# Moving the last stage of a mixture-of-experts layer into the expert loop, and changing the order of the tiles

## What was changed

1. **Order of tiles.** After the first 13, a tile belongs to a token group and an expert: all tiles whose rows begin in group 0's share, expert by expert, then group 1's, and so on. `MT` stays 113. `tiles_until(g)` is a bound worked out beforehand: after so many tiles, all rows of groups up to `g` are done (36, 46, 58, 59, 73, 87, 101, 113).
2. **Last stage in the loop.** The 49 row tiles form 27 units of one or two (`UN`): 22 with two, 5 with one. Each has a tile number `at`: 40, 43, 50, 53, 56, 62, 65, then every third tile to 104, then 106, 108, 110, 112, and 117, 119, 121 for the last three. The engines' loops run to 133 (`TURNS`). In iteration `at` SP loads the unit's rows of `ys` (512 KB); at `at+2` ACT makes the normalised rows again from `x`; at `at+3` DVE does `mix` (two weighted additions for each row tile, statistics) and POOL `add_beta`; at `at+4` ACT the root; at `at+5` DVE `scales`; at `at+6` ACT `hat`; at `at+7` DVE `finish_rows`; at `at+9` SP stores (256 KB).
3. **Weights.** The softmax weights are made once, for all tokens (L-numbers of `share_of`, `ratio_of`, `keep`, `base_of` go). A result row is product + `b2`, without a weight. PE no longer adds anything.
4. **Row extras.** `xs` has 259 columns and not 261; in place of the second load of the whole rows, SP loads their last three numbers (12 bytes for each row).
5. **Relu** is all ACT's. `kept_ready` is gone from SP's waits. `turn_x(1)` comes ahead of the routing of the last group, and `prefix(NDG - 1)` on PE comes after `up(1)`, not `up(0)`. The tile table is made in three steps with three small PE steps between them (tiles 2, 4, 6).

```diff
+UN, _at = [], 0
+for _g, (_t, _n) in enumerate(DG):
+    for _j in range(0, _n, 2):
+        _at = max(tiles_until(_g) + 4, _at + (3 if _g < 6 else 2))
+        UN.append((_g, _t + _j, min(2, _n - _j), _at))
...
# SP
-                    sp.dma_start(X3[:, t % XBUFS, :], xs[ds(row, P), :]).then_inc(x3_in[t % XBUFS], 16)
+                    sp.dma_start(X3[:, t % XBUFS, :], xs[ds(row, P), C:XW]).then_inc(x3_in[t % XBUFS], 16)
...
+                def load_y(i):
+                    g, t, n, at = UN[i]
+                    u, full = i % YBUFS, n if i < NU - 1 else n - 1
+                    for b in range(OBUFS):
+                        sp.wait_ge(o_sent[b], 16 * len(range(b, tiles_until(g), OBUFS)))
+                    if i >= YBUFS:
+                        sp.wait_ge(var4, i - YBUFS + 1)
+                    sp.dma_start(y_two[u][:, 0:full]..., ys[2 * t * P:2 * (t + full) * P, :]...).then_inc(y_in[u], 16)
...
                         sp.wait_ge(x_turned, t + 1)
-                        sp.wait_ge(kept_ready, t + 1)
                         sp.wait_ge(home_ready, t + 1)
...
                         load(t + XBUFS)
+                    for i in due(t, 0):
+                        load_y(i)
+                    for i in due(t, 9):
+                        store(i)
# ACT
-                    for j in range(4 if t < SOLO else 3):
+                    for j in range(4):
...
+                    if t == 8:
+                        act.wait_ge(gap_ready, 1)
+                        act.activation(wex[:, :], wex[:, :], ACT.Exp).then_inc(ratio_ready, 1)
+                        act.activation(warm[:, 1:2], ones1[:, :], ACT.Sqrt)
+                    for i in due(t, 6):
+                        hat(i)
+                    for i in due(t, 4):
+                        root4(i)
+                    for i in due(t, 2):
+                        bring_back(i)
# POOL
+                for t in range(TURNS):
+                    if t < MT:
+                        send(t)
+                    for i in due(t, 3):
+                        add_beta(i)
# PE
-                    if t == 0:
+                    if t == 1:
                         prefix(NDG - 1)
# DVE
+                def out_of(t, e):
...
+                    nc.vector.tensor_tensor(O3[o], PS[:, 6 * u, 0:C], b2_bc[:, ds(e, 1), :]..., ALU.add).then_inc(o_ready, 1)
+                def mix(i):
+                    g, t, n, at = UN[i]
+                    y, z, u = y_two[i % YBUFS], z_row[i % ZBUFS], i % 2
+                    dve.wait_ge(y_in[i % YBUFS], y_loads(i))
+                    dve.wait_ge(xn_back, i + 1)
+                    for k in range(2):
+                        for j in range(n):
+                            ins = nc.vector.scalar_tensor_tensor(z[:, j, :], y[:, j, k, :], wsm[k][:, t + j:t + j + 1], z[:, j, :], ALU.mult, ALU.add)
+                        link(ins)
+                    # bn_stats and bn_aggr for each row tile, variance + EPS -> var4
+                def finish_rows(i):
+                    dve.wait_ge(hat_ready, i + 1)
+                    link(nc.vector.tensor_tensor(z[:, 0:n, :], z[:, 0:n, :], gamma_bc..., ALU.mult))
+                    dve.wait_ge(beta_added, i + 1)
+                    nc.vector.tensor_tensor(z[:, 0:n, :], z[:, 0:n, :], XH[:, t:t + n, :], ALU.add).then_inc(out_ready, 1)
...
                 turn_x(0)
+                turn_x(1)
                 last_route()
+                for t in range(TURNS):
+                    if t + 1 < MT and t >= 1:
+                        turn_x(t + 1)
+                        home_of(t + 1)
+                    # t == 2, 4, 6: the table; 7, 9: the weights
+                    for i in due(t, 3):
+                        mix(i)
+                    for i in due(t, 5):
+                        scales(i)
+                    for i in due(t, 7):
+                        finish_rows(i)
+                    if 1 <= t <= MT:
+                        out_of(t - 1, e)
```

More of the change, by code:

```diff
@@ L225, in build @@
         assert at[0] <= D_AT
[L226 to L236, removed]
+        take, at = carve(W, D_AT)
+        y_two = [take([2, 2, C], fp32) for _ in range(YBUFS)]
+        z_row = [take([2, C], fp32) for _ in range(ZBUFS - 2)] + z_more
+        assert at[0] <= D_AT + 4 * XB_U * GT * XW
         ident = sb("ident", [P, P], fp32)
@@ L485, in build, with y_loads, stores, due @@
         y_in = [sem(f"y_in{b}") for b in range(YBUFS)]
-        y_summed = sem("y_summed")
         def up_out(u, j):
             return PS[:, 2 + 2 * u, j * P:(j + 1) * P] if j < 3 else PS[:, 3 + 2 * u, 0:P]
[L491 to L498, removed]
+        def y_loads(i):
+            return 16 * (i // YBUFS + 1) + (16 if i == NU - 1 else 0)
+        def stores(i):
+            return 16 * (i // ZBUFS + 1) + (16 if i == NU - 1 else 0)
+        def due(t, lag):
+            return [i for i in range(NU) if UN[i][3] + lag == t]
+        xn_back = sem("xn_back")
         var4 = sem("var4")
@@ L503, in build @@
         hat_ready = sem("hat_ready")
-        scaled_ready = sem("scaled_ready")
         out_ready = sem("out_ready")
[L506 to L518, removed]
+        out_sent = [sem(f"out_sent{b}") for b in range(ZBUFS)]
         with nc.Block() as block:
@@ L711, in row_of @@
                         n = min(1 if t < SOON or t % 4 else 4, MT - t)
-                        for i, row in enumerate(numbers(mybir.EngineType.SP, tile_r, t, n, XROWS)):
+                        for i, row in enumerate(numbers(mybir.EngineType.SP, (soon_r, late_r), t, n, XROWS)):
                             rows_at[t + i] = row
@@ L776, in _ @@
-                for g in range(YBUFS):
-                    load_y(g)
-                for g in range(NFG):
-                    if g + YBUFS < NFG:
-                        load_y(g + YBUFS)
-                    if g not in FADD:
-                        store(g)
-                for g in range(NFG - len(FADD) - SBUFS, NFG):
-                    wait_out(sp, g)
+                    for i in due(t, 0):
+                        load_y(i)
+                    for i in due(t, 9):
+                        store(i)
@@ L786, in _ @@
+                sp.wait_ge(mm2_done, MT)
+                for i in range(NU - ZBUFS, NU):
+                    sp.wait_ge(out_sent[i % ZBUFS], stores(i))
             @block.scalar
```

544 lines of the change are left out of this document (242 added, 302 removed).

## What the kernel has to compute

```python
h0    = layernorm(x)                              # [6250, 256]
logit = h0 @ gate_w + gate_b                      # 16 experts
vals, idx = top_k(logit, 2)
w     = softmax(vals)
sel_k = relu(h0 @ w1[idx_k] + b1[idx_k]) @ w2[idx_k] + b2[idx_k]     # w1: 256x512, w2: 512x256
y     = h0 + w_0 * sel_0 + w_1 * sel_1
out   = x + layernorm(y) * gamma + beta
```

## Baseline

| | us |
|---|---|
| median of three runs | 892.42 (891.14 to 905.38) |
| span of the profiled execution, first to last instruction | 882.4 |
| median less span (launch and end, outside the span) | 10.0 |
| PE busy | 741.0 (84%) |
| DVE busy | 676.2 (77%) |
| ACT busy | 475.4 (54%) |
| POOL busy | 282.7 (32%) |

### One profiled run, no edit

The page is one execution under the profiler, slowest core; times in us unless marked ns, Lnnn a source line. Parts: engine busy times, 40 slices in busy tenths (PEclk is TensorE's granted clock), DMA queues, the critical chain, the costliest instruction groups (busy, mean ns, idle before and its releaser), DMA issues.

```text
span 882.4 us, 21305 instructions
## 1 busy us (share of the span) xinstructions
PE 741.0 (84%) x6322; PEld 643.2 (73%) x6322; DVE 676.2 (77%) x1837; ACT 475.4 (54%) x1199; POOL 282.7 (32%) x313
## 2 busy tenths in 40 slices
PE   3555788888885776897899999999999999998893
PEld 3555355555555765876889999999998999997682
DVE  6999699999963688776757777777776777775597
ACT  5995677777635675653334444444444444443253
POOL 8400000000000457777734544544422222223010
PEclk9999699999997676568999999999999999999796
DMA  9850444445616944459999999899999999893999
GB/s 270 223 162 1 130 148 152 165 142 175 172 64 237 227 133 145 128 152 292 254 278 280 267 264 263 266 264 261 269 254 335 323 260 273 262 262 116 353 319 200
DMA packets 156240, 192.82 MB, mean 219 GB/s; under 512 B 78235, under 2 KB 125262, under 8 KB 153036
## 3 DMA queue, kind: packets, MB, share of 16 engines
q1 hardware_dynamic: 127048, 109.40, 44.7%
q10 hardware_dynamic: 15448, 51.04, 17.4%
q0 software_dynamic: 13632, 31.03, 11.2%
HBM read 151.05 MB, written 40.34 MB: 217 GB/s over the span
## 4 chain that ended last, share of the span: by engine, by line
PE 60%; DVE 23%; issue 8%; DMA 3%; ACT 3%; SPq 2%; DVEq 0%; ACTq 0%; POOL 0%; POOLq 0%
PE PS L1296 21%; PE PS L1308 19%; DVE W L1357 8%; PE PS L1334 4%; DVE W L1388 3%; DVE W L1423 3%; PE PS L1090 3%; PE PS L1186 2%; PE PS L1201 2%; DMA R<-xs 2%; PE PS L1214 2%; PE PS L1110 2%; SPq L719 2%; PE PS L1054 1%; DVE st L1464 1%
## 5 line engine op out<-in xcount | busy, mean ns | idle before, releaser
L1296 PEld LDWEIGHTS PS<-R,W 128*128 128x128 f32 x1808 | 223.1, 195 | 17.2 <-DVE R L1640 11.9
L1296 PE MATMUL PS<-R,W 128*128 128x128 f32 x1808 | 225.1, 278 | 9.7 <-DVE R L1640 9.7
L992 ACT ACTIVATE R<-PS,b1T 128x128 f32<-128x128 f32 x350 | 102.9, 367 | 233.9 <-PE PS L1296 233.8
L1308 PE MATMUL PS<-W,R 128*128 x904 | 213.9, 380 | 0.0
L610 POOL DMA_INDIRECT ys<-W,R x113 | 109.7, 971 | 230.9 <-DVE W L1692 228.5
L1308 PEld LDWEIGHTS PS<-W,R 128*128 128x128 f32 x904 | 163.6, 191 | 17.4
L1357 DVE TENSOR_TENSOR W<-R,W 128x3136 bf16<-128x3136 bf16 (+1 forms) x104 | 157.2, 1571 | 0.7 <-PE PS L1070 0.7
L890 ACT ACTIVATE W<-PS 128x1024 f16<-128x1024 f32 x104 | 106.2, 1023 | 38.0 <-PE PS L1090 32.0
L603 POOL DMA_INDIRECT xs<-W,slot_i x98 | 101.8, 1039 | 75.0 <-DVE slot_i L1522 46.3
L1090 PE MATMUL PS<-W,table 114*128 114x512 f16 x208 | 66.3, 403 | 26.3 <-DVE W L1388 25.9
L595 POOL MEMSET R<- 128x261 f32 x1 | 0.3, 317 | 226.4 <-PEq L1132 226.4
(11 more groups left out here) (264 smaller groups left out, 1028.9 us busy)
## 6 DMA issues: line engine op xcount, KB each, us to landing
W<-in_L_ffn_w ACTq DMA_DIRECT2D x96, 512.0 KB, 5.0
W<-key_rows SPq DMA_DIRECT2D x26, 784.0 KB
W<-in_L_ffn_w SPq DMA_DIRECT2D x33, 512.0 KB, 8.5
R<-xs SPq DMA_DIRECT2D x113, 130.5 KB
W<-ys SPq DMA_DIRECT2D x4, 2048.0 KB, 13.0
R<-xs SPq DMA_DIRECT2D x224, 32.0 KB
XH<-in_x SPq DMA_DIRECT2D x6, 896.0 KB, 11.7
W<-xs SPq DMA_DIRECT2D x116, 32.0 KB
```

The source lines that it names most:

```text
L992: last = act.activation(HT3[:, u, j, :], up_out(u, j), ACT.Relu, bias=b1T[:, ds(e, 1), j])
L1296: last = nc.tensor.matmul(up_out(u, j), W1S[b][:, k, j * P:(j + 1) * P], XT3[:, u, k, :], start=(k == 0), stop=(k == 1))
L1308: last = nc.tensor.matmul(PS[:, 6 * u, 0:C], HT3[:, u, j, :], wt2(e * W2COLS, j), start=(j == 0), stop=(j == 3))
```

## A guess before measuring

PE was taken to bound the loop at 3.51 us a tile, with 69.6 us behind it to attack. Span 882.4 − 33.6 (tail) − 8 (head) + 4 (transfers) = 844.8, plus 10.0 outside: 854.8, forecast 855, range 843 to 877.

## Measured

The edit saved 4.0% of the run time.

The changed kernel takes **855.38 us** (median of five runs, 851.31 to 859.99), the kernel before beside it 893.73; the ratio is 0.9595, its 95% interval 0.9555 to 0.9634. The forecast was 855, its range 843 to 877. The number is right, but two of its terms and the 10.0 us outside the span were not. One run of number 8 (862.57, over 1.5% above its fastest) is left out of its ratio as slow; its median without that run is 852.11.

What follows compares the result with a forecast made beforehand.

Steps and rivals of the forecast that it cites:

- 10.0 us outside the span: Time of a run outside the profiled span, added to the forecast span of 844.8 us to give 854.8.
- The tail: Behind the last down matmul: 69.6 us become 36, −33.6, since only the last units remain there.
- The head: Loop's start: wait before up 1 gone, up 10 at 436.2 instead of 445.93; −8 us, bounds 3 and 11.3.
- The transfers: DMAs and SP's queue in the loop: the units' added traffic costs +4 us, bounds 0 and 22.
- the first rival: The transfers become the loop's bound, costing 18 us in place of 4, 869 in all; chance 0.20.
- DVE, ACT, POOL: Units' work on these engines in the loop fits beside PE's 3.51 us a tile; 0 us for each.
- DVE held at `y_in`: Rival: DVE waits for units' loads, PE idles and drops its clock, 3.8 us a unit, 942; chance 0.06.
- Units falling behind the loop: Rival: units wait for late tiles, so most run behind the loop; tail as before, 884; chance 0.05.

Runs made afterwards that it cites:

- number 8: Changed kernel with last tile's `out_of` ahead of units' work, ACT bringing rows back first, last three units loaded at once into W2's space: 853.96 us, 0.9541.
- number 4: Changed kernel with the units' loads and stores cut to a sixteenth (an eighth for units of one row tile), arithmetic kept: 848.28 us, ratio 0.9500.
- number 9: The three tail edits of number 8 on the changed kernel, with a finished unit's store ahead of the three late loads: 851.27 us, ratio 0.9572.
- number 2: Changed kernel with the head's order undone (`turn_x(1)` back behind the last routing, `prefix` back to tile 0): 857.88 us, ratio 0.9602.
- 11: Changed kernel with POOL's saved-up sends of the first 28 tiles held to four for every three tiles of PE: 856.47 us, ratio 0.9617.
- number 3: Changed kernel with one more early tile (14, not 13) filled from the first four groups, so not waiting for all scatters: 860.45 us, ratio 0.9627.
- number 10: Changed kernel with the units' loads and stores started by ACT in its own queue, not by SP: 849.66 us, ratio 0.9561.
- 5 to 9: Includes one run not named elsewhere: changed kernel with ACT bringing back `x` ahead of root and scaling of earlier units, 854.88 us, ratio 0.9589.
- number 6: Changed kernel with POOL's addition of beta cut to 8 of 256 columns: 857.79 us, ratio 0.9634.
- number 5: Changed kernel with a unit's load started ahead of the next tile's rows in SP's list: 855.45 us, ratio 0.9586.

## Looking back

### Why the prediction was right, and where not

**The tail: right.** −33.6 was said; 69.6 and 70.1 became 38.3, so −31.3 to −31.8. The last result row is made 1.4 us later than worked out (5.3 instead of 3.9), because the two additions beside POOL's `add_beta` take 1.9 to 2.4 and not 0.88: `mix` was priced at 2.9 from rows in which POOL is silent, and takes 4.1 (832.69 to 836.77). I had the bound in the two `ys` buffers; it was DVE's and ACT's order at least as much: with almost no bytes (number 4) the tail stayed 38.3, and the gaps before the last two `mix` end on ACT. The three edits of number 9 took 4.8.

**The head: the step failed.** −8 was said, 3 at the least. Up 10 started at 436.51, as worked out (436.2), but engines by stretch, of the changed kernel and of the one before, show PE only 2.1 us busier:
```profile
397.00:470.00 73.00, 64.62 (x419) 58.61 (x420) 31.64 (x131) 21.00 (x71) 45.39 (x46) 0.95 0.89 256
```
```profile
397.00:470.00 73.00, 62.53 (x399) 57.46 (x400) 49.13 (x210) 26.71 (x92) 45.97 (x48) 0.93 0.95 277
```
The rest came back as stalls at four tiles between 446 and 466 (2.26, 0.76, 1.62, 1.89 us, and 1.3 of lower clock). SP asked for tile 13 only 7.7 us after the last scatter's end on POOL (437.2 to 444.96), where I had 2.4; the last 1.8 us of that it waited for the scatters' landing. The row with 4.00 us of waiting was the warning: I named that stall, priced it at 5.6, and took 8 all the same. Undoing the order cost nothing (number 2). What holds tiles 12 to 17 isn't settled: it is not the units' bytes (4) and not the sends (11), and number 3 doesn't tell. Two causes stay that weren't tried. One is the scatters' own traffic and landing. The other is the one that number 10 found in the loop: up to tile 16 SP also starts `w1`, 512 KB, in its own queue ahead of each tile's small loads, after a wait for an up group (L356 at 435.81, L741 at 437.10); from tile 17 on `w1` is ACT's. SP's last start of `w1` is at 456.57, and the last of the four stalls is before up 16, at 465.49; from 470 to 560 us, before the first unit's transfers, PE is busy in all of the 90 us.

**The transfers: +4 was said, 7 to 8 measured.** By the profile, PE's idle time from tile 40 on is 6.7 us and 1.3 more at the lower clock, where the profiles of before lost 0.9 and 2.5; by time, number 4 gained 7.1 (855.38 − 848.28). The forecast of a DMA share of 1.0 at 300 GB/s was too high: 0.93 and 273, and 0.96 and 284 where PE had no stalls (number 10). The reason was mis-stated too. I took the DMA engines' share for the limit, and the first rival was that limit in full; the cause is the place in SP's queue. In nine profiles with the units' transfers in SP's queue (the changed kernel and numbers 2, 3, 5 to 9, 11) PE is busy 222.0 to 225.9 us of 230; in the two with them in ACT's, 230.00. The 3.94 us of the earlier trace rows, four small loads behind a 1 MB store, was the row that pointed to it, and the prediction read it as SP's time for issues. As to the 12-byte rows: in SP's queue of number 10, 560 to 790 us,
```profile
q1 hardware_dynamic: 46897, 8.66, 21.2%
```
a packet takes 16.6 ns of an engine on average (0.212 x 16 x 230,000 / 46,897). The records of the single packets in that trace tell them apart: 9.2 ns for 12 bytes, 19.6 for 256, 197 for 4,096 (`w1`), where I had given 24 to each of the small ones. The Trainium skill, "DMA: Bandwidth & Descriptors", Specifications, asks for 512 B or more to reach the line rate and has smaller transfers pay a read-modify-write. For the rate these packets agree (13 bytes a ns at 256 bytes, 21 at 4,096); but the 12-byte rows cost 1.2 us of an engine for each tile (128 x 9.2 ns) and not the 3.1 that I gave them at most, so here the rule was no reason to fear them.

**DVE, ACT, POOL: right, DVE's size partly by luck.** DVE is busy 2.8 us a tile (184.79 in the 65.5 tiles of 560 to 790 in number 10; 2.8 said). But some 16 us of the stretch are time beside POOL's additions (173.75 in the changed kernel, 157.32 in number 6), which the sum didn't have; without them a tile has some 2.5. None of the three is what PE waits for in the loop: it waits for transpositions whose rows came late.

**The 10.0 outside the span: wrong, and it paid for the other errors.** It is 1.7 us. The profiled span of before was that of a quick execution. Against the medians the sum was −37.6, and 893.73 to 855.38 is −38.4; against the profiled spans (882.4 and 883.5 to 858.2) it is only −24.2 to −25.3. The head's 6, the transfers' 3 to 4 and the tail's 2 account for 11 to 12 of these 12 to 13 us. So the terms were too hopeful by some 12 us, and the number came out because the timed runs of before are slower than its profiled ones (893.73 against 884.1) and the changed kernel's profiled run is 4.6 slower than its median. That the number hit 855 so closely is luck. Where the timed runs of before lose that stays open. They spread with the granted clock: nine of them with 0.916 or more took 885.8 to 889.5 us, nine with 0.905 or less 894.0 to 900.8; but the two profiled ones, at 0.913 and 0.919, are below them all.

**The rivals.** DVE held at `y_in`: 7.1 us of waits in the loop, and number 5 took them away for nothing. Units falling behind the loop: no, the tail is 38.3. The transfers as bound: their kind of stall is there, at half the price (8, not 18), by another mechanism.

### What to carry to other kernels

Before calling the DMA engines full, look at which queue the late transfer stands in: a small load that the loop needs soon must not share a queue with large ones that aren't urgent; moving them cost nothing here and gave 6 to 8 us by the medians (855.38 to 849.66, and 851.27 to 843.02), and 6 us or more of the loop (417.3 to 423.4 became 410.9 and 409.9). In an epilogue that runs inside a loop, put the last tile's own output ahead of the units' work, and look for every store that stands behind a new wait. A span and the median of other runs are not two parts of one time: what lies outside the span is read from the same execution.

### What the hardware showed that I had not expected

- **POOL's additions hold up DVE.** An operation of DVE on 128x2 took 1173 ns on average beside POOL's 128x512 addition and 167 without it (number 6); two 128x256 additions took 1.9 us instead of 0.88 where POOL's addition started within 0.03 us of them (838.06 and 838.09). The Trainium skill, "GPSIMD Engine Reference", section 8, Key points, says that the two share their SBUF interfaces and contend when DVE runs in a 2-port mode or has two SBUF inputs. The DVE operations here have two SBUF inputs, so these rows agree; the sizes are theirs.
- **A queue holds back small loads at a share of 0.93.** With the units' transfers in ACT's queue, at 284 GB/s, PE waited for nothing; with them in SP's, at 273, it lost 5.4 of 230 us.
